# Scores of four heads a pass, probabilities turned by VectorE, and keys spread by ScalarE instead of by DMA

## Chip, core and metric

The kernel runs on one NeuronCore of a Trainium2 chip. A core has TensorE (PE in the profile; its weight loads are PEld), VectorE (DVE), ScalarE (ACT), GpSimd (POOL) and SyncE (SP, which here issues the transfers). Matmul results go to PSUM, eight banks of 512 float32 values in each of 128 partitions; all else is in SBUF. The metric is the device time of one execution, in microseconds.

## What is computed

The input `x` is 128 sequences of 32 tokens of 256 features. The reference, cut to what matters (`adaln` pools 8 blocks of 4 tokens, weights them by a softmax, adds a projection of the result to each token, and normalises the token):

```python
h = adaln(x)                                   # [128, 32, 256]
q, k, v = split(h @ W_attn + b_attn, 3)        # 32 heads of 8 features
scores = einsum('bhqd,bhkd->bhqk', q, k) / sqrt(8)
scores = where(causal, scores, -10000.0) + alibi
probs = softmax(scores, -1)                    # 32 x 32 for each head and sequence
x = x + (einsum('bhqk,bhkd->bhqd', probs, v) as [128, 32, 256]) @ W_proj + b_proj
out = x + ffn(gru(x))                          # GRU: 32 steps in sequence, 128 sequences at once
```

All of it is float32. The attention part takes the first 258 us of the profiled execution, and the GRU with the feed-forward layer the rest.

## The kernel before

**Tiling.** Four sequences of 32 tokens fill 128 partitions and make a tile; there are NT = 32 tiles, in NG = 8 groups of GT = 4. The main loop has one `tile_step(g, i)` for each tile n = 4g + i, on each engine in its own written order, with semaphores between the engines. An engine works strictly in its order; so a wait at the head of its queue holds all behind it. A step here begins where TensorE starts the scores of tile n + 1.

**What one step does, in TensorE's order.** For i = 0 it first transposes the normalised tokens of the next group (L1231). Then `scores(n+1)` (L1327), `transpose_attn(n-1)` (L1363: the attention output of tile n-1, to `ps_m`), `transpose_probs(n)` (L1340: eight 128x128 transposes of the probabilities, to `ps_t`), `project_out(n-1)` (L1371), the work for the next group (i = 0: keys, i = 1: queries, L1267; i = 2: values, L1276), and `probs_v(n)` (L1351).

**Scores.** 8 heads of 8 features lie in 64 partitions. A query tile of 64 partitions x 32 tokens stands against `kbd`, in which the keys of each of the 8 heads stand in columns of their own, zero in the partitions of the other heads: 16 matmuls of 64 x 32 by 256 columns, which the trace shows as 32 instructions. `kbd` is set to zero once (L462, GpSimd); then ScalarE writes the keys of a group densely to `kn` (`k_chunk`, L621), and SyncE spreads them with 16 transfers a group (`load_k`, L380).

**Softmax.** VectorE masks (`softmax_mask`, L955, 2 halves of 512 columns) and takes the maxima (`softmax_max`, L963). The maximum is subtracted from the first half by VectorE (L969) and from the second by GpSimd (L531). ScalarE takes the exponential (L637), and after TensorE's transposes it copies the probabilities out of PSUM (`probs_out`, L570, `pT`). VectorE divides by the row sums (`normalise`, L976 and L980), TensorE transposes the result, and ScalarE copies it out (`attn_out`, `oT`), for which `project_out` waits. VectorE adds the product to `xf` (`residual`, L992); for the last tiles but one (`BY_POOL`) ScalarE copies it out (`projection_out`, L652, `xo`) and GpSimd adds it (L539).

**Tokens of the group after next.** In step i = 2 VectorE adds the projection (L877), takes statistics (L913, L921), GpSimd turns them into 1/sigma (`inverse_std`, L469 to L475), and in step i = 3 ScalarE normalises four tiles (`normalise_tokens`, L599), which TensorE transposes at the head of the next group's first step.

## Time and profile before

| | us |
|---|---|
| median of the runs | 445.61 (443.76 to 445.76, 3 runs) |
| the profiled execution's own time | 445.15 |
| its span in the trace | 443.3 |
| TensorE busy | 423.8 (96%) |
| VectorE busy | 326.1 (74%) |
| ScalarE busy | 236.4 (53%) |
| GpSimd busy | 93.2 (21%) |

The span is what the trace covers; 1.85 us of the execution lie outside of it. Busy time is a sum over the whole span and says nothing of order: an engine of 53% can still be the one that another waits for. The timeline rows give a start and a length in us, merged where instructions of one kind follow each other; the length of a merged row reaches to the modelled end of its last instruction, so it overlaps the next row a little, and spacing is best read from start to start. A row of a group by line gives the count, the busy time in us, the mean length of one in ns, and the idle time of the engine just before them. Where an instruction follows another at once, the two lengths overlap by about 0.1 us.

### The profile page before, as it was taken

Reading aid. Unit: us, or ns where it says so; the run is one execution under the profiler, and the core shown is the slowest. Engines: PE = TensorE matmul, PEld = TensorE weight load, DVE = VectorE, ACT = ScalarE, POOL = GpSimd, SP = SyncE. Lnnn points to the kernel's source line nnn. Section 1 sums busy time; section 2 is a strip of 40 time slices with the busy share of each in tenths; the row PEclk is TensorE's granted clock in tenths of the full one; section 3 lists DMA queues with packets and bytes.
Section 4 is the critical chain, followed back from the end, with each engine's and each line's share of the span. In section 5 each row is a group of like instructions: output and inputs, shape, how many; then the busy total and the mean of one; then the engine's idle time right before and its main releaser. Section 6 shows DMA issues by size and latency. Waiting matters only on the chain.

```text
span 443.3 us, 13432 instructions
## 1 busy us (share of the span) xinstructions
PE 423.8 (96%) x5448; PEld 350.9 (79%) x5448; DVE 326.1 (74%) x995; ACT 236.4 (53%) x553; POOL 93.2 (21%) x114
## 2 busy tenths in 40 slices
PE   8899999999999999999999899999999999999994
PEld 5656687786877878778687698899999999999984
DVE  3587888798888877879777844677776677777665
ACT  7355657566575675755666753444444444444341
POOL 7663142432132221322235500000000000000000
PEclk9999999999999999999999999999999999999999
DMA  7942413223133141231213000001000000000001
GB/s 289 394 183 70 135 40 100 70 61 109 35 90 96 50 120 39 86 95 53 74 33 92 27 1 2 0 2 47 20 31 24 25 24 26 25 24 25 24 25 71
DMA packets 34268, 30.36 MB, mean 68 GB/s; under 512 B 4128, under 2 KB 29344, under 8 KB 34208
## 3 DMA queue, kind: packets, MB, share of 16 engines
q1 hardware_dynamic: 34208, 29.51, 20.5%
q8 instruction: 43, 0.70, 0.7%
q14 instruction: 17, 0.14, 0.1%
HBM read 16.92 MB, written 8.39 MB: 57 GB/s over the span
## 4 chain that ended last, share of the span: by engine, by line
PE 75%; DVE 15%; ACT 4%; issue 3%; POOL 1%; DVEq 0%; ACTq 0%; POOLq 0%
PE ps_a L1267 10%; PE ps_s L1432 7%; PE ps_t L1432 6%; PE ps_o L1432 6%; PE ps_s L1327 6%; PE ps_s L1488 5%; PE ps_t L1488 5%; PE ps_a L1488 4%; PE ps_t L1340 4%; PE ps_m L1371 4%; PE ps_m L1488 4%; PE ps_o L1351 3%; PE ps_m L1363 3%; DVE mx L963 2%; ACT y L599 2%
## 5 line engine op out<-in xcount | busy, mean ns | idle before, releaser
L531 POOL TENSOR_TENSOR sc<-masked,mx 128x512 f32<-128x512 f32 x32 | 45.7, 1429 | 143.3 <-DVE mx L963 143.3
L955 DVE COPY_PREDICATED masked<-kst,ps_s 128x512 f32<-128x512 int32 x64 | 44.1, 736 | 6.1 <-PE ps_s L1327 5.8
L1267 PE MATMUL ps_a<-yT_r,w_qkv_r 128*128 128x512 f32 x180 | 46.0, 403 | 1.3 <-DVE yT_r L936 0.9
L754 ACT ACTIVATE zg<-ps_t,brz 128x128 f32<-128x128 f32 x64 | 20.1, 365 | 39.6 <-PE ps_t L1432 37.3
L963 DVE TENSOR_REDUCE mx<-masked 128x16 f32<-128x512 f32 x64 | 40.5, 674 | 0.0
L1267 PEld LDWEIGHTS ps_a<-yT_r,w_qkv_r 128*128 128x128 f32 x180 | 32.6, 188 | 9.6 <-issue 2.8
L637 ACT ACTIVATE sc<-sc 128x512 f32<-128x512 f32 x64 | 37.3, 621 | 4.2 <-DVE sc L969 2.9
L1101 DVE SCALAR_TENSOR_TENSOR rg<-ps_o,vec,rg 128x128 f32<-128x128 f32 x64 | 19.5, 346 | 24.8 <-PE ps_o L1432 23.8
L570 ACT ACTIVATE pT<-ps_t 128x512 f32<-128x512 f32 x64 | 34.9, 595 | 4.5 <-PE ps_t L1340 3.4
L1327 PE MATMUL ps_s<-kbd,qn 64*32 64x256 f32 x1024 | 36.3, 382 | 0.8 <-issue 0.8
L1432 PEld LDWEIGHTS ps_s<-hT,w_hh 128*128 128x128 f32 x256 | 33.1, 191 | 4.9 <-DVE hT L1119 2.8
L1432 PE MATMUL ps_s<-hT,w_hh 128*128 128x128 f32 x256 | 34.4, 277 | 1.3 <-DVE hT L1119 1.0
L1371 PE MATMUL ps_m<-oT,w_p 128*128 128x128 f32 x256 | 34.3, 277 | 0.5 <-ACT oT L570 0.5
L1432 PE MATMUL ps_o<-hT,w_hh 128*128 128x128 f32 x256 | 33.8, 275 | 0.0
L1432 PE MATMUL ps_t<-hT,w_hh 128*128 128x128 f32 x256 | 33.8, 275 | 0.0
L1340 PE MATMUL ps_t<-kst,sc 128*128 128x128 f32 x256 | 33.6, 273 | 0.2 <-issue 0.2
L754 ACT ACTIVATE rg<-ps_s,brz 128x128 f32<-128x128 f32 x64 | 20.1, 365 | 24.6 <-PE ps_s L1432 24.6
L570 ACT ACTIVATE h_r<-hT 128x256 fp32r<-128x256 f32 x32 | 13.4, 417 | 35.7 <-DVE hT L1119 35.7
L1371 PEld LDWEIGHTS ps_m<-oT,w_p 128*128 128x128 f32 x256 | 31.1, 192 | 0.9 <-ACT oT L570 0.7
L1432 PEld LDWEIGHTS ps_t<-hT,w_hh 128*128 128x128 f32 x256 | 31.2, 192 | 0.1
L1432 PEld LDWEIGHTS ps_o<-hT,w_hh 128*128 128x128 f32 x256 | 31.1, 192 | 0.0
L1340 PEld LDWEIGHTS ps_t<-kst,sc 128*128 128x128 f32 x256 | 28.8, 141 | 1.0 <-issue 0.8
(159 smaller groups left out, 827.2 us busy)
## 6 DMA issues: line engine op xcount, KB each, us to landing
xf<-in_x_feat SPq DMA_DIRECT2D x8, 512.0 KB, 9.5
xg<-in_x_tok SPq DMA_DIRECT2D x8, 512.0 KB, 5.1
kbd<-kn SPq DMA_DIRECT2D x128, 32.0 KB, 1.9
v_dram<-vn SPq DMA_DIRECT2D x16, 256.0 KB, 2.5
vbd<-v_dram SPq DMA_DIRECT2D x64, 64.0 KB, 2.1
out_feat<-ost SPq DMA_DIRECT2D x16, 256.0 KB, 2.0
w_qkv<-in_wqkv SPq DMA_DIRECT2D x1, 768.0 KB, 9.7
w_ih<-in_wih SPq DMA_DIRECT2D x1, 768.0 KB, 13.3
```

What stands on the lines that cost most here:

```text
L531: nc.gpsimd.tensor_tensor(shifted, kept, m.unsqueeze(2).to_broadcast([P, NH // 2, S]), ALU.subtract).then_inc(sc_sub[1], 1)
L570: return nc.scalar.activation(dst, src, ACT.Copy)
L637: nc.scalar.activation(part, part, ACT.Exp).then_inc(sc_exp, 1)
L754: nc.scalar.activation(dst[:, c, :], gate_part(gate, c, t), ACT.Sigmoid, bias=brz[:, b0 + c:b0 + c + 1]).then_inc(done, 1)
L955: nc.vector.copy_predicated(kept, keep.unsqueeze(1).to_broadcast([P, NH // 2, S]), ps_s[:, h * 512:(h + 1) * 512].rearrange("p (h k) -> p ...
L963: nc.vector.tensor_reduce(m, kept, axis=AX_X, op=ALU.max).then_inc(sc_max, 1)
L1267: last = nc.tensor.matmul(bank, w_qkv_r[a][:, c, first_col + m * P:first_col + (m + 1) * P], yT_r[b][:, c, :], start=(a == b == c == 0), s ...
L1327: last = nc.tensor.matmul(ps_s[b * S:(b + 1) * S, out_cols], qn[rows, g % 2, c, cols], kbd[rows, c, :, cols], start=True, stop=True, tile_ ...
L1340: last = nc.tensor.transpose(ps_t[:, col:col + P], sc[:, p, col:col + P], ident)
L1371: last = nc.tensor.matmul(ps_m[:, E + m * P:E + (m + 1) * P], w_p[:, c, m * P:(m + 1) * P], oT[:, c, :], start=(c == 0), stop=(c == C - 1))
L1432: last = nc.tensor.matmul(dst, w_hh[:, c, col + m * P:col + (m + 1) * P], old[:, c, :], start=c == 0 and (first or (which is None and m == ...
L1488: last = nc.tensor.matmul(dst, w_r[a][:, c, col:col + P], rhs_r[b][:, c, :], start=first, stop=(c == C - 1 and a == 1), skip_group_check=True)
```

## The change

**Scores.** Four heads, not eight, stand down the partitions: a query tile is 32 partitions x 32 tokens, and `kbd` holds KH = 4 versions of the keys, each with three of four rows zero. For each sequence and chunk, four matmuls of 32 x 32 by 128 columns are issued, one for each quarter of the rows, each to another quarter of the columns of the array, and to another 32 partitions of the same PSUM bank. A tile has 32 such matmuls; they signal once for the tile, not once for each half. The scores of a sequence now have queries and keys in 32x32 blocks.

**Probabilities.** Because of this, VectorE can transpose them in 32x32 blocks from `sc` to `pT` in SBUF (`transpose_probs` on VectorE, two instructions of 128x512). TensorE's eight transposes and ScalarE's two copies of a tile go.

**Keys.** `k_chunk` writes `kbd` straight out of PSUM with four ScalarE copies for each of the two chunks, each with a scale (1 or 0 for each partition) and a bias (the key bias, or 0). `kn`, the zeroing of `kbd` and the 16 transfers a group go; `kbd` is doubled. Queries and values go to other PSUM banks, and some waits with them.

**Moved.** GpSimd subtracts the maximum in both halves. ScalarE copies out the projection for all tiles but the last, and GpSimd adds it; `inverse_std` comes ahead of that addition. The exponentials of tile n are taken in step n, one ahead of `attn_out` and one behind it, not at the end of step n-1. VectorE takes the maxima after its transposes, and the statistics of tokens after the maxima.

```diff
-RH = 2
-KH = P // RH // 8
 NQ = NH // HG
-HW = NQ // 2
+KH = NQ // C
...
-BY_POOL = range(NT - GT, NT - 1)
+BY_POOL = range(NT - 1)
...
+    quad_row = np.arange(P)[:, None] % KH == np.arange(KH)
...
-            kbd = attention_only.enter_context(nc.sbuf_tensor("kbd", [P, C, KH, GC], F32))
+            kbd = attention_only.enter_context(nc.sbuf_tensor("kbd", [P, 2, C, KH, GC], F32))
...
-            def load_k(k, half):
-                cols = slice(half * TH * P, (half + 1) * TH * P)
-                for h in range(KH):
-                    sp.dma_start(kbd[h:P:KH, :, h, cols], kn[h:P:KH, :, cols]).then_inc(k_in[half], DMA)
...
-                sp.wait_ge(k_out, 2 * g + 4)
-                sp.wait_ge(sc_mm, 8 * g + 4)
-                load_k(g + 1, 0)
-                sp.wait_ge(sc_mm, 8 * g + 8)
-                load_k(g + 1, 1)
...
-            nc.gpsimd.memset(kbd[:, :, :, :], 0.0).then_inc(zeroed, 1)
...
-                _, kept, shifted, m = halves(n % 2)[1]
-                pool.wait_ge(sc_max, 2 * n + 2)
-                nc.gpsimd.tensor_tensor(shifted, kept, m.unsqueeze(2).to_broadcast([P, NH // 2, S]),
-                                        ALU.subtract).then_inc(sc_sub[1], 1)
+                for h, kept, shifted, m in halves(n % 2):
+                    pool.wait_ge(sc_max, 2 * n + h + 1)
+                    nc.gpsimd.tensor_tensor(shifted, kept, m.unsqueeze(2).to_broadcast([P, NH // 2, S]),
+                                            ALU.subtract).then_inc(sc_sub, 1)
...
+                    if i == 2 and g + 2 < NG:
+                        inverse_std(g + 2)
                     if n - 1 in BY_POOL:
                         residual(n - 1, (n - 1) // GT, (n - 1) % GT)
                     if i == 1 and g + EARLY < NG:
                         block_sums(g + EARLY)
-                    if i == 2 and g + 2 < NG:
-                        inverse_std(g + 2)
...
-                if m == 0 and k >= 1:
-                    for half in range(GH):
-                        act.wait_ge(k_in[half], KH * DMA * k)
-                nc.scalar.activation(kn[:, m, :], ps_a[:, m * GC:(m + 1) * GC], ACT.Identity,
-                                     bias=b_qkv[:, C + m:C + m + 1], scale=1.0).then_inc(k_out, 1)
+                if m == 0 and k >= 2:
+                    act.wait_ge(sc_mm, GT * (k - 1))
+                for j in range(KH):
+                    nc.scalar.activation(kbd[:, k % 2, m, j, :], ps_a[:, m * GC:(m + 1) * GC], ACT.Identity,
+                                         bias=bk[:, m, j:j + 1], scale=quad_row[:, j:j + 1]).then_inc(k_out, 1)
...
-            def softmax_exp(n, p):
-                for h in range(2):
-                    act.wait_ge(sc_sub[h], n + 1)
-                    part = sc[:, p, h * 512:(h + 1) * 512]
-                    nc.scalar.activation(part, part, ACT.Exp).then_inc(sc_exp, 1)
-            def probs_out(n):
-                for h in range(2):
-                    act.wait_ge(pt_mm, 2 * n + h + 1)
-                    act.wait_ge(pv_mm, n)
-                    copy_out(pT[:, h * HW:(h + 1) * HW, :].rearrange("p q n -> p (q n)"),
-                             ps_t[:, h * 512:(h + 1) * 512]).then_inc(pt_out, 1)
+            def softmax_exp(n, p, h):
+                act.wait_ge(sc_sub, 2 * n + h + 1)
+                part = sc[:, p, h * 512:(h + 1) * 512]
+                nc.scalar.activation(part, part, ACT.Exp).then_inc(sc_exp, 1)
...
+                softmax_exp(n, n % 2, 0)
                 if i == 0 and not last_group:
                     round_y(g + 1, 0)
                     round_y(g + 1, 1)
                 if n > 0:
                     attn_out(n - 1)
-                probs_out(n)
+                softmax_exp(n, n % 2, 1)
+                if n - 1 in BY_POOL:
+                    projection_out(n - 1)
                 if i == 0 and not last_group:
                     k_chunk(g + 1, 0)
...
-                if n - 1 in BY_POOL:
-                    projection_out(n - 1)
-                if n + 1 < NT:
-                    softmax_exp(n + 1, (n + 1) % 2)
...
-                        dve.wait_ge(sc_sub[h], n)
-                    dve.wait_ge(sc_mm, 2 * n + h + 1)
+                        dve.wait_ge(sc_sub, 2 * n + h - 1)
+                    dve.wait_ge(sc_mm, n + 1)
...
-            def softmax_shift(n, p):
-                _, kept, shifted, m = halves(p)[0]
-                dve.wait_ge(sc_max, 2 * n + 1)
-                nc.vector.tensor_tensor(shifted, kept, m.unsqueeze(2).to_broadcast([P, NH // 2, S]),
-                                        ALU.subtract).then_inc(sc_sub[0], 1)
+            def transpose_probs(n, p):
+                dve.wait_ge(pv_mm, n)
+                for h in range(2):
+                    cols = slice(h * 512, (h + 1) * 512)
+                    dve.wait_ge(sc_exp, 2 * n + h + 1)
+                    nc.vector.transpose(pT[:, cols], sc[:, p, cols]).then_inc(pt_out, 1)
...
+                if i == 0 and g + 1 < NG:
+                    rest_of_y(g + 1)
                 if n + 1 < NT:
                     softmax_mask(n + 1, (n + 1) % 2)
-                if i == 0 and g + 1 < NG:
-                    rest_of_y(g + 1)
                 if norm_ahead and i == 2:
                     add_proj(g + 2, ps_a)
                 if i == 0 and g == 2:
                     cond_scores(3)
+                if i == 0 and g in (0, 2):
+                    cond_shift(2 + g // 2)
+                transpose_probs(n, n % 2)
                 if i == 1 and g in (0, 2):
                     keep_weights(2 + g // 2)
                 if norm_ahead and i == 1:
                     select_blocks(g + 2)
+                if n + 1 < NT:
+                    softmax_max(n + 1, (n + 1) % 2)
...
                     token_stats(g + 2)
-                if n + 1 < NT:
-                    softmax_max(n + 1, (n + 1) % 2)
-                    softmax_shift(n + 1, (n + 1) % 2)
-                if i == 0 and g in (0, 2):
-                    cond_shift(2 + g // 2)
...
-                bank = ps_a[:, m * GC:(m + 1) * GC]
+                bank = (ps_a if done is k_mm else ps_t)[:, m * GC:(m + 1) * GC]
...
-                pe.wait_ge(k_in[i // 2], KH * DMA * (g + 1))
+                pe.wait_ge(k_out, C * KH * (g + 1))
                 pe.wait_ge(q_out, C * (g + 1))
                 if not first:
                     pe.wait_ge(sc_out, 2 * n)
-                for c in range(C):
-                    for r in range(RH):
-                        rows = slice(r * P // RH, (r + 1) * P // RH)
-                        for b in range(TB):
-                            cols = slice(i * P + b * S, i * P + (b + 1) * S)
-                            out_cols = slice((r * C + c) * KH * S, (r * C + c + 1) * KH * S)
-                            last = nc.tensor.matmul(ps_s[b * S:(b + 1) * S, out_cols], qn[rows, g % 2, c, cols],
-                                                    kbd[rows, c, :, cols], start=True, stop=True,
-                                                    tile_position=(r * P // RH, b * S))
-                        if c == C - 1:
-                            last.then_inc(sc_mm, 1)
-            def transpose_probs(n, p, first=False):
-                for h in range(2):
-                    pe.wait_ge(sc_exp, 2 * n + h + 1)
-                    if not first:
-                        pe.wait_ge(pt_out, 2 * n - 1 + h)
-                    for q in range(HW):
-                        col = (h * HW + q) * P
-                        last = nc.tensor.transpose(ps_t[:, col:col + P], sc[:, p, col:col + P], ident)
-                    last.then_inc(pt_mm, 1)
+                for b in range(TB):
+                    cols = slice(i * P + b * S, i * P + (b + 1) * S)
+                    for c in range(C):
+                        out_col = score_column(c * KH, b)
+                        for r in range(HG):
+                            rows, head = slice(r * S, (r + 1) * S), (r + c) % HG
+                            last = nc.tensor.matmul(
+                                ps_s[head * S:(head + 1) * S, out_col:out_col + KH * S], qn[rows, g % 2, c, cols],
+                                kbd[rows, g % 2, c, :, cols], start=True, stop=True,
+                                tile_position=(r * S, head * S))
+                last.then_inc(sc_mm, 1)
...
-                transpose_probs(n, n % 2, first=(n == 0))
```

**ScalarE, steps 12 and 13** (group 3, i = 0 and 1). `sc` are the scores, `oT` the attention output, `yT_r` the tokens, `kn` and `kbd` the keys, `qn` the queries. Before:

```order
L637 ACTIVATE sc<-sc 128x512 x2
L570 ACTIVATE yT_r<-ps_a 128x512 x2
L570 ACTIVATE oT<-ps_m 128x256
L570 ACTIVATE pT<-ps_t 128x512 x2
L621 ACTIVATE kn<-ps_a,b_qkv 128x512 x2
L637 ACTIVATE sc<-sc 128x512 x2
L570 ACTIVATE oT<-ps_m 128x256
L570 ACTIVATE pT<-ps_t 128x512 x2
```

Now:

```order
L626 ACTIVATE sc<-sc 128x512
L559 ACTIVATE yT_r<-ps_a 128x512 x2
L559 ACTIVATE oT<-ps_m 128x256
L626 ACTIVATE sc<-sc 128x512
L634 ACTIVATE xo<-ps_m,b_out 128x128 x2
L610 ACTIVATE kbd<-ps_a,bk,kst 128x512 x8
L626 ACTIVATE sc<-sc 128x512
L559 ACTIVATE oT<-ps_m 128x256
L626 ACTIVATE sc<-sc 128x512
L634 ACTIVATE xo<-ps_m,b_out 128x128 x2
L601 ACTIVATE qn<-ps_t,bq 128x512 x2
```

The two key copies have become eight, and the next step's exponential and `oT` stand behind them.

**TensorE, steps 12 and 13.** `ps_s` are the scores, `on` the divided attention output, `ps_t<-kst,sc` the transposes of the probabilities. Before:

```order
L1327 MATMUL ps_s<-kbd,qn 32x256 x16
L1363 MATMUL ps_m<-kst,on 128x128 x2
L1340 MATMUL ps_t<-kst,sc 128x128 x8
L1371 MATMUL ps_m<-oT,w_p 128x128 x4
L1267 MATMUL ps_a<-yT_r,w_qkv_r 128x512 x12
L1351 MATMUL ps_o<-vbd,pT 32x40 x32
L1327 MATMUL ps_s<-kbd,qn 32x256 x16
L1363 MATMUL ps_m<-kst,on 128x128 x2
L1340 MATMUL ps_t<-kst,sc 128x128 x8
```

Now:

```order
L1316 MATMUL ps_s<-kbd,qn 32x128 x32
L1346 MATMUL ps_m<-kst,on 128x128 x2
L1354 MATMUL ps_m<-oT,w_p 128x128 x4
L1249 MATMUL ps_a<-yT_r,w_qkv_r 128x512 x12
L1334 MATMUL ps_o<-vbd,pT 32x40 x32
L1316 MATMUL ps_s<-kbd,qn 32x128 x32
L1346 MATMUL ps_m<-kst,on 128x128 x2
L1354 MATMUL ps_m<-oT,w_p 128x128 x4
```

Nothing stands any more between the transposes of the attention output (`ps_m<-kst,on`) and the projection that needs ScalarE's copy of them (`ps_m<-oT,w_p`).

**GpSimd, around the step i = 2 of group 3.** `xf<-xo,xf` is the addition of the projection, `rstd` and `centre` are `inverse_std`. Before:

```order
L531 TENSOR_TENSOR sc<-masked,mx 128x512 x3
L469 TENSOR_TENSOR rstd<-mv,eps_t 128x4
L470 TENSOR_TENSOR centre<-mv,minus_one 128x4
L472 TENSOR_TENSOR rstd<-rstd,minus_half 128x4
L475 TENSOR_TENSOR centre<-centre,rstd 128x4
L531 TENSOR_TENSOR sc<-masked,mx 128x512 x4
```

Now:

```order
L520 TENSOR_TENSOR sc<-masked,mx 128x512 x2
L528 TENSOR_TENSOR xf<-xo,xf 128x4x32 x2
L520 TENSOR_TENSOR sc<-masked,mx 128x512 x2
L528 TENSOR_TENSOR xf<-xo,xf 128x4x32 x2
L520 TENSOR_TENSOR sc<-masked,mx 128x512 x2
L458 TENSOR_TENSOR rstd<-mv,eps_t 128x4
L459 TENSOR_TENSOR centre<-mv,minus_one 128x4
L461 TENSOR_TENSOR rstd<-rstd,minus_half 128x4
L464 TENSOR_TENSOR centre<-centre,rstd 128x4
L528 TENSOR_TENSOR xf<-xo,xf 128x4x32 x2
```

Two subtractions now stand ahead of `inverse_std`, and an addition behind it.

## Rows read from the trace of the kernel before

**Rows 1.** Busy time over group 3: PE, PEld, DVE, ACT, POOL; clock, DMA share:

```profile
130.87:158.48 27.61, 26.96 (x520) 21.55 (x519) 22.80 (x59) 17.41 (x34) 7.18 (x8) 1.00 0.29 81
```

**Rows 2.** TensorE in order of time, steps 12 to 15 (start, length, what):

```profile
130.87 1.09 PE L1327 MATMUL ps_s<-kbd,qn 64*32 64x256 f32 x32
131.90 0.44 PE L1363 MATMUL ps_m<-kst,on 128*128 128x128 f32 x2
132.17 1.04 PE L1340 MATMUL ps_t<-kst,sc 128*128 128x128 f32 x8
133.04 1.06 PE L1371 MATMUL ps_m<-oT,w_p 128*128 128x128 f32 x8
134.19 3.04 PE L1267 MATMUL ps_a<-yT_r,w_qkv_r 128*128 128x512 f32 x12
...
137.89 1.09 PE L1327 MATMUL ps_s<-kbd,qn 64*32 64x256 f32 x32
...
140.06 1.06 PE L1371 MATMUL ps_m<-oT,w_p 128*128 128x128 f32 x8
...
145.15 1.09 PE L1327 MATMUL ps_s<-kbd,qn 64*32 64x256 f32 x32
...
152.43 1.14 PE L1327 MATMUL ps_s<-kbd,qn 64*32 64x256 f32 x32
...
158.48 1.09 PE L1327 MATMUL ps_s<-kbd,qn 64*32 64x256 f32 x32
```

**Rows 3.** ScalarE in order of time, steps 12 and 15:

```profile
132.37 0.38 ACT L570 ACTIVATE oT<-ps_m 128x256 f32<-128x256 f32 x1 [0.24 <-PE ps_m L1363]
...
135.86 0.69 ACT L621 ACTIVATE kn<-ps_a,b_qkv 128x512 f32<-128x512 f32 x1 [1.97 <-PE ps_a L1267]
...
155.67 2.06 ACT L599 ACTIVATE y<-y,centre,rstd 128x256 f32<-128x256 f32 x4
```

**Rows 4.** Groups by line, ScalarE (busy us, mean ns of one, idle before):

```profile
L637 ACT ACTIVATE sc<-sc 128x512 f32<-128x512 f32 x64 | 37.3, 621 | 4.2 <-DVE sc L969 2.9 <-POOL sc L531 1.2
L570 ACT ACTIVATE pT<-ps_t 128x512 f32<-128x512 f32 x64 | 34.9, 595 | 4.5 <-PE ps_t L1340 3.4
...
L599 ACT ACTIVATE y<-y,centre,rstd 128x256 f32<-128x256 f32 x32 | 16.7, 595 | 4.2 <-DVE centre L906 3.1 <-POOL centre L475 1.2
...
L570 ACT ACTIVATE x_r<-xf 128x256 fp32r<-128x256 f32 x32 | 11.2, 402 | 2.1 <-DVE xf L992 2.1
...
L652 ACT ACTIVATE xo<-ps_m,b_out 128x128 f32<-128x128 f32 x6 | 1.9, 366 | 0.8 <-PE ps_m L1371 0.8
```

**Rows 5.** Groups by line, GpSimd:

```profile
L539 POOL TENSOR_TENSOR xf<-xo,xf 128x128 f32<-128x128 f32 x6 | 3.0, 529 | 1.8 <-ACT xo L652 1.8
```

**Rows 6.** VectorE in order of time, steps 12 and 14:

```profile
132.11 1.37 DVE L955 COPY_PREDICATED masked<-kst,ps_s 128x512 f32<-128x512 int32 x2
...
148.84 1.40 DVE L913 BATCH_NORM_STATS2 st<-y 128x6 f32<-128x256 f32 x4
150.15 1.27 DVE L963 TENSOR_REDUCE mx<-masked 128x16 f32<-128x512 f32 x2
```

**Rows 7.** GpSimd in order of time, step 14 to 15:

```profile
151.50 1.43 POOL L531 TENSOR_TENSOR sc<-masked,mx 128x512 f32<-128x512 f32 x1 [8.18 <-DVE mx L963]
...
154.34 0.20 POOL L475 TENSOR_TENSOR centre<-centre,rstd 128x4 f32<-128x4 f32 x1
```

**Rows 8.** ScalarE in order of time, the first key copies:

```profile
30.77 1.26 ACT L621 ACTIVATE kn<-ps_a,b_qkv 128x512 f32<-128x512 f32 x2 [1.55 <-PE ps_a L1254]
```

**Rows 9.** Groups by line, TensorE, the scores:

```profile
L1327 PE MATMUL ps_s<-kbd,qn 64*32 64x256 f32 x1024 | 36.3, 382 | 0.8 <-issue 0.8
```

**Rows 10.** TensorE, scores of tiles 30 and 31, last probabilities times values:

```profile
243.86 1.09 PE L1327 MATMUL ps_s<-kbd,qn 64*32 64x256 f32 x32
...
248.73 1.09 PE L1327 MATMUL ps_s<-kbd,qn 64*32 64x256 f32 x32
...
256.20 0.80 PE L1351 MATMUL ps_o<-vbd,pT 128*32 128x40 f32 x64
```

84 lines of the change are left out of this document (47 added, 37 removed).

## The prediction

> **What bounds the kernel now.** I read the busy times first, then the timelines of one group of four steps in the middle of the attention part, and last who waits for whom there. The change touches only the attention part (258 of 443 us); the GRU part stays as it is. In group 3 TensorE is busy for 26.96 of 27.61 us, VectorE for 22.80, ScalarE for 17.41, GpSimd for 7.18 [rows 1]: TensorE bounds it. The starts of the scores cut the group into steps of 7.02, 7.26, 7.28 and 6.05 us [rows 2]. The first three are TensorE's own work. The fourth is a chain: `y` is normalised by ScalarE 10.52 us after the start of step 14 (155.67 - 145.15, [rows 2, 3]), and TensorE can begin the next group's scores 2.81 us later. ScalarE and GpSimd have slack as sums, but they stand in strict order, and the change puts work on both where TensorE waits for what is queued behind it.
>
> **TensorE's saving.** Eight transposes a tile go: 0.87 us from L1340's start to L1371's, and L1340 starts 0.27 behind L1363 [rows 2]. But these 0.87 us cover something. `project_out` needs `oT`, which ScalarE copies from 0.47 to 0.85 us after L1363 starts [rows 2, 3]. Without the transposes `project_out` starts no earlier than 0.90 behind L1363, where it now starts 1.14 behind. So the saving is 0.24 us a step, not 0.87.
>
> **Scores.** Now 32 instructions of 64 rows and 256 columns take 1.03 us from start to start of what follows. After the change there are twice as many of half the columns on a quarter of the rows, the same sum of columns. One lasts 0.38 us, so that 32 of them in 1.03 us overlap strongly [rows 2, 9]. Eight places of the array are used now (64*32 pieces, two by four), and eight are used then (the four of one chunk and the four of the other). I take 1.03 again; below, 0.8 if the finer pieces overlap better; above, twice as much if only the four of one chunk run at once. VectorE's mask gets one signal for the tile instead of the first half's: +0.16, an estimate from the mask starting 1.24 behind the scores [rows 2, 6].
>
> **Transfers and zeroing.** The 16 transfers a group and the memset of `kbd` go. TensorE's idle time before all scores is 0.8 us in sum, none of it put down to a DMA [rows 9], so the gain is zero to 0.8; I take 0.
>
> **Keys on ScalarE: the first big term.** Eight copies of 128x512 out of PSUM with a scale and a bias for each partition, where there were two with a bias. No row shows that copy. A plain copy of this size takes 0.595 us; an activation of 256 columns with both scalars takes 0.595 against 0.402 without [rows 4], so both cost 0.19 and one copy is 0.79, a following one 0.10 less (four `y` take 2.06 in a row, [rows 3]). Eight: 0.79 + 7 x 0.69 = 5.6 us. The low end is the spacing of copies with a bias only, 0.57 ([rows 8]: 1.26 - 0.69), so 4.7.
> Where it lies: in step i = 0, counted from its start, L1363 starts at 1.03, `project_out` at 1.93, the key matmuls at 2.80 (now there is a wait of 0.28: L1267 starts 1.15 behind L1371, which needs 0.87), the first key copy 1.67 later at 4.47 [rows 2, 3], the last ends at 10.05. The step itself is 1.03 + 0.90 + 4.85 - 0.28 = 6.50 (now 7.02). In step i = 1, ScalarE has still to do the exponential (0.62, spacing 0.52, [rows 4]) and then `oT`, which ends at 10.85. So `project_out` starts at 10.89, that is 4.39 into step i = 1, while TensorE could have started at 1.93. From there to the next step are 5.09 us (145.15 - 140.06, [rows 2]): step i = 1 takes 9.48, now 7.26. Both steps: 15.98 against 14.28, **+1.70** a group. This is the wait that the change adds; queued behind it on TensorE are the queries, `probs_v` and the next scores.
>
> **VectorE and GpSimd: the second big term.** A transpose of 128x512 has no row. It is one pass over 512 columns like the maximum, 0.59 apart in [rows 6]; I take 0.60 each, 0.3 as the low and 1.2 as the high end. The Trainium skill, VectorE: DVE Perf Modes, has 58 + 512 cycles at 0.96 GHz for a pass from SBUF to SBUF, an estimate of 0.59 us; no run here shows it yet.
> VectorE loses the subtraction and the addition and gains 1.2 us of transposes a step, so its sum stays near 23 of some 30 us. What matters is the chain to `y`. In step i = 2 the first maximum ends now at 5.59 (150.15 + 0.59 - 145.15); then +0.16 for the mask, +1.20 for the transposes put before it, -1.31 for the statistics put behind it [rows 6]: 5.64. GpSimd starts 0.17 later and subtracts twice: 1.39 + 1.43, to 8.63; `inverse_std` takes 1.62 (from the end of its neighbour to 154.54, [rows 7]), to 10.25; the addition of the projection, two of 0.53 [rows 5], to 11.27. Only then may ScalarE copy the next projection out (two of 0.37 [rows 4], 0.63 in sum), and behind that in its queue stands `y`: 11.95, where it is 10.52 now. So i = 2 and 3 together take 14.76, now 13.33: **+1.43** in groups 2 to 5. In groups 0 and 1 TensorE's block products fill most of that gap already: +0.5 each, an estimate. Groups 6 and 7 have no such chain.
>
> **Ends.** At the start the key copies begin at 30.77 [rows 8] and end some 4.3 us later; they delay the projection of group 1 and its tokens. Following the same queues, tile 2's scores come 1.9 later (bounds 0 and 4.3), and step 1 costs 1.3 more for its share of the ScalarE wait. In the last group there is no projection work; a step is 4.87 now [rows 10] and becomes a loop: mask of a half 0.63 (which waits for GpSimd to be done with it), two transposes 1.2, maximum 0.59, 0.17, two subtractions 2.82: 5.41, and I take 5.45 with the hand-overs. Two such steps +1.2. From the scores of tile 31 to its `probs_v` are now 7.47 us; then the loop's wait ends at 2.8, and mask, transposes, maximum and subtractions at 8.2; exponential 0.62, transpose 0.6 and the hand-overs: 9.65, **+2.2**.
>
> **Sum.** Six groups x 1.70 = 10.2; step 1 1.3; start 1.9; 4 x 1.43 = 5.7; 2 x 0.5 = 1.0; end 3.4: +23.5. The profiled execution took 445.15 us, 0.46 less than the median of the runs: 468.7 in its terms, **469** in the median's.
>
> **Rivals.** *Scores at half rate, or transposes at twice the price.* Half rate is +1.03 in i = 0 and in i = 2 (the rest is hidden by ScalarE's wait), so 2.1 x 7 and 4 in the last group: +18, 487. Transposes of 1.2: +1.2 in the chain to `y` of six groups and in four last steps: +12, 481. The finer pieces and the missing row speak for it, the equal sum of columns against. 0.13.
> *The row quarters take turns.* Now the two row halves write two banks; then four row quarters write one bank at a time. If they had to take turns, two instructions would be in flight, not eight: +3.1 a tile in about 18 places, +56, 525. Against it: they write other partitions, and today's pieces of one bank that write other partitions do overlap [rows 9]. 0.03. The Trainium skill, TensorEngine Tiling (Array Packing), Restrictions and Gotchas, says that different row tiles cannot access the same PSUM bank simultaneously; by it 525 would be nearest. [...]
> *Not slower.* One mechanism: ScalarE gets through the key copies before `oT` is wanted. `oT` is wanted at 6.50 + 1.50 = 8.0, less 0.52 for the exponential, so the eight must fit between 4.47 and 7.5: under 0.38 us each. Then step i = 1 saves 0.24 like the others, about 0.8 a group; if the chain to `y` keeps its 10.52 too, 7 x 0.8 = -5.5: 440. A slower chain with fast copies is 452. No copy of 512 columns in the trace is under 0.59 long. 0.14, most of it for what I have not seen.
> *The forecast*, one mechanism with sizes as above: 0.70. It reaches from 457 (copies 0.57 apart, transposes 0.3) to about 480.
>
> **Numbers.** A measurement of this kernel tells about 0.5% from no change. Faster by more 0.10, within 0.04, slower 0.86. The range takes in the forecast's bounds and most of the first rival: 455 to 486.
>
> **What would show it.** Right: ScalarE's eight key copies in one row of some 5.6 us, behind it `oT`, and TensorE idle for about 2.5 us before the first `project_out` after them; `y` some 12 us behind the start of step i = 2; GpSimd busy for over 80 us more; the GRU part unchanged. Wrong: the copies 0.5 apart or less; scores over 1.3 us from start to start; a transpose off 0.6; `oT` waiting for TensorE, not for ScalarE's queue.

## Result and profile after the change

The changed kernel takes 476.72 us (median of four runs, 476.66 to 483.66) where the kernel before takes 445.65 (median of four runs). The medians stand at 1.070 to 1; the ratio over all runs is 1.0746, 95% interval 1.0646 to 1.0846. The longest run, 483.66, had a mean granted clock of 0.945, the three others 0.967 to 0.970. The profiled execution took 476.66 us, span 474.9. The forecast was 469 with a range from 455 to 486: right in sign and inside the range, 8 us under the time.

The page of the kernel after, its busy times and two of its rows by slice (40 equal slices of the span):

```profile
span 474.9 us, 14885 instructions
...
PE 416.6 (88%) x6216; PEld 346.2 (73%) x6216; DVE 329.5 (69%) x972; ACT 251.0 (53%) x593; POOL 134.3 (28%) x201
...
PE   8898797788788877977878769999999999999995
...
PEclk9998999999889889999997998999999999999999
```

Two things stand out beside [rows 1]. TensorE, busy for 26.96 of 27.61 us before, now has gaps in the whole attention part (mostly sevens and eights up to slice 24). And its granted clock is below full in several slices. The second was nowhere in my sum.

The new or changed groups, by line (busy us, mean ns of one, idle before):

```profile
L520 POOL TENSOR_TENSOR sc<-masked,mx 128x512 f32<-128x512 f32 x64 | 66.3, 1056 | 122.6 <-DVE mx L945 122.6
L953 DVE STREAM_TRANSPOSE pT<-sc 128x512 f32<-128x512 f32 x64 | 42.5, 691 | 9.2 <-ACT sc L626 9.1
L610 ACT ACTIVATE kbd<-ps_a,bk,kst 128x512 f32<-128x512 f32 x64 | 43.8, 782 | 8.8 <-PE ps_a L1249 7.2
L1316 PE MATMUL ps_s<-kbd,qn 32*32 32x128 f32 x2048 | 38.8, 276 | 1.9 <-issue 1.9
```

TensorE in order of time over one group in which the clock held (start, length, what, idle before). These answer [rows 2]; the scores' rows cut it into steps i = 1, 2, 3 of group 4:

```profile
184.66 1.15 PE L1316 MATMUL ps_s<-kbd,qn 32*32 32x128 f32 x64
185.74 0.44 PE L1346 MATMUL ps_m<-kst,on 128*128 128x128 f32 x2
188.94 1.16 PE L1354 MATMUL ps_m<-oT,w_p 128*128 128x128 f32 x8 [2.76 <-ACT oT L559]
...
194.14 1.14 PE L1316 MATMUL ps_s<-kbd,qn 32*32 32x128 f32 x64
...
200.81 1.15 PE L1316 MATMUL ps_s<-kbd,qn 32*32 32x128 f32 x64
202.84 0.44 PE L1346 MATMUL ps_m<-kst,on 128*128 128x128 f32 x2 [0.88 <-DVE on L963]
203.76 1.16 PE L1354 MATMUL ps_m<-oT,w_p 128*128 128x128 f32 x8 [0.47 <-ACT oT L559]
205.39 0.79 PE L1334 MATMUL ps_o<-vbd,pT 128*32 128x40 f32 x64 [0.48 <-DVE pT L953]
...
208.28 0.98 PE L1316 MATMUL ps_s<-kbd,qn 32*32 32x128 f32 x52
```

ScalarE in the same group; this answers [rows 3]:

```profile
182.63 5.46 ACT L610 ACTIVATE kbd<-ps_a,bk,kst 128x512 f32<-128x512 f32 x8 [0.77 <-PE ps_a L1249]
187.94 0.67 ACT L626 ACTIVATE sc<-sc 128x512 f32<-128x512 f32 x1
188.46 0.42 ACT L559 ACTIVATE oT<-ps_m 128x256 f32<-128x256 f32 x1
...
205.47 2.07 ACT L588 ACTIVATE y<-y,centre,rstd 128x256 f32<-128x256 f32 x4
```

The picture that was forecast is there: eight key copies in one row of 5.46 us, behind them the exponential and `oT`, and TensorE idle for 2.76 us in front of `project_out`, whose matmuls start 4.28 us into step i = 1 (forecast 4.39). The step takes 194.14 - 184.66 = 9.48 us, the forecast to the hundredth; that is partly chance, since `project_out` starts 0.11 us sooner than forecast and what follows it takes 5.20 us, 0.11 more. Over the whole span TensorE waits 25.7 us for `oT` now.

What was not forecast is the clock. TensorE by itself, in windows of 1 us, in group 2's step i = 1 and in group 4's (window, busy, granted clock, DMA share, GB/s):

```profile
120.00:121.00 1.00, 0.23 (x2) 1.00 0.00 0
121.00:122.00 1.00, 0.00 (x0) 1.00 0.00 0
122.00:123.00 1.00, 0.78 (x4) 0.69 0.00 0
123.00:124.00 1.00, 1.00 (x7) 0.50 0.00 0
124.00:125.00 1.00, 1.00 (x4) 0.50 0.00 0
125.00:126.00 1.00, 1.00 (x5) 0.60 0.00 0
126.00:127.00 1.00, 1.00 (x6) 1.00 0.00 0
187.00:188.00 1.00, 0.00 (x0) 1.00 0.00 0
188.00:189.00 1.00, 0.06 (x1) 1.00 0.00 0
189.00:190.00 1.00, 1.00 (x9) 1.00 0.00 0
190.00:191.00 1.00, 1.00 (x6) 1.00 0.00 0
```

Behind the wait of group 2 (1.99 us, after one of 0.52) the granted clock is 0.50, the lower of the two levels (1.2 of 2.4 GHz), until 125.8. In that stretch TensorE works more slowly: `project_out` shows a length of 1.96 us, and 1.16 in group 4. The step takes 11.18 us. Behind the wait of 2.76 us in group 4 the clock stays full. Steps i = 1 were 9.46, 11.18, 11.02, 9.48, 9.47 and 12.04 us in groups 1 to 6: the clock fell in three of six. It fell in other places too: at the start (from 40.5 to 43.9 us), in steps i = 3 of groups 2 and 3, and in the tail. In those two steps TensorE had stood still just before, with nothing to wait for that the profile shows (it puts such time down to `issue`): for 1.37 us inside the scores in group 2, and in group 3 here:

```profile
172.17 0.41 PE L1346 MATMUL ps_m<-kst,on 128*128 128x128 f32 x2 [1.90 <-issue]
```

### The profile page after: what moved, and what is told of

It reads as the page before. It is cut to its first block, busy times and chain, and to the rows that moved or that the text cites. A ratio compares the mean times of both kernels' runs of the same rounds, so it can differ in the third digit from the quotient of the medians.

```text
span 474.9 us, 14885 instructions
## 1 busy us (share of the span) xinstructions
PE 416.6 (88%) x6216; PEld 346.2 (73%) x6216; DVE 329.5 (69%) x972; ACT 251.0 (53%) x593; POOL 134.3 (28%) x201
## 4 chain that ended last, share of the span: by engine, by line
PE 65%; ACT 15%; DVE 13%; issue 5%; POOL 1%; DVEq 0%; POOLq 0%; ACTq 0%
ACT kbd L610 8%; PE ps_s L1417 7%; PE ps_t L1417 6%; PE ps_o L1417 6%; PE ps_m L1354 6%; PE ps_t L1249 5%; PE ps_s L1472 5%; PE ps_s L1316 5%; PE ps_t L1472 4%; PE ps_a L1472 4%; PE ps_m L1472 3%; DVE pT L953 3%; PE ps_o L1334 2%; PE ps_a L1249 2%; ACT y L588 2%
## 5 line engine op out<-in xcount | busy, mean ns | idle before, releaser
L520 POOL TENSOR_TENSOR sc<-masked,mx 128x512 f32<-128x512 f32 x64 | 66.3, 1056 | 122.6 <-DVE mx L945 122.6
L1354 PE MATMUL ps_m<-oT,w_p 128*128 128x128 f32 x256 | 40.4, 305 | 25.7 <-ACT oT L559 25.7
L953 DVE STREAM_TRANSPOSE pT<-sc 128x512 f32<-128x512 f32 x64 | 42.5, 691 | 9.2 <-ACT sc L626 9.1
L610 ACT ACTIVATE kbd<-ps_a,bk,kst 128x512 f32<-128x512 f32 x64 | 43.8, 782 | 8.8 <-PE ps_a L1249 7.2
L1316 PE MATMUL ps_s<-kbd,qn 32*32 32x128 f32 x2048 | 38.8, 276 | 1.9 <-issue 1.9
L1334 PEld LDWEIGHTS ps_o<-vbd,pT 128*32 128x32 f32 x2048 | 23.4, 116 | 14.6 <-issue 13.6
L1316 PEld LDWEIGHTS ps_s<-kbd,qn 32*32 32x32 f32 x2048 | 29.3, 105 | 5.4 <-issue 4.1
L634 ACT ACTIVATE xo<-ps_m,b_out 128x128 f32<-128x128 f32 x62 | 19.4, 364 | 25.8 <-PE ps_m L1354 25.8
L528 POOL TENSOR_TENSOR xf<-xo,xf 128x128 f32<-128x128 f32 x62 | 31.6, 534 | 0.8 <-ACT xo L634 0.8
L1334 PE MATMUL ps_o<-vbd,pT 128*32 128x40 f32 x2048 | 27.2, 210 | 5.2 <-DVE pT L953 5.2
```

The lines of the kernel that those rows point to most:

```text
L520: nc.gpsimd.tensor_tensor(shifted, kept, m.unsqueeze(2).to_broadcast([P, NH // 2, S]), ALU.subtract).then_inc(sc_sub, 1)
L610: nc.scalar.activation(kbd[:, k % 2, m, j, :], ps_a[:, m * GC:(m + 1) * GC], ACT.Identity, bias=bk[:, m, j:j + 1], scale=quad_row[:, j:j + ...
L953: nc.vector.transpose(pT[:, cols], sc[:, p, cols]).then_inc(pt_out, 1)
L1316: last = nc.tensor.matmul(ps_s[head * S:(head + 1) * S, out_col:out_col + KH * S], qn[rows, g % 2, c, cols], kbd[rows, g % 2, c, :, cols], ...
L1334: last = nc.tensor.matmul(ps_o[32 * b:32 * b + 32, q * 40:(q + 1) * 40], pT[:, prob_block(q, b)], vbd[:, :, i // TH, b, col:col + HD], sta ...
L1354: last = nc.tensor.matmul(ps_m[:, E + m * P:E + (m + 1) * P], w_p[:, c, m * P:(m + 1) * P], oT[:, c, :], start=(c == 0), stop=(c == C - 1))
```

## Where the 31.6 us lie

From the starts of the scores in both traces, step by step, in us (the profiled executions, spans 474.9 and 443.3):

| part | before | after | difference | forecast |
|---|---|---|---|---|
| start of the trace to the scores of tile 2 | | | +3.9 | +1.9 |
| step 1 (group 0, i = 1) | 7.79 | 8.99 | +1.2 | +1.3 |
| group 0, i = 2 and 3 | 14.28 | 14.99 | +0.7 | +0.5 |
| i = 0 and 1 of groups 1 to 6 | 87.44 | 103.52 | +16.1 | +10.2 |
| of these groups 1, 4, 5 (clock held) | 42.86 | 48.38 | +5.5, 1.84 each | 1.70 each |
| i = 2 and 3 of groups 1 to 6 | 78.37 | 86.11 | +7.7 | +6.2 |
| of these groups 4 and 5 (clock held) | 26.68 | 28.29 | 0.81 each | 1.43 each |
| last two whole steps | 9.68 | 9.53 | -0.1 | +1.2 |
| scores of tile 31 to the end of its `probs_v` | 8.28 | 9.41 | +1.1 | +2.2 |
| from there to the end (GRU part) | 186.33 | 187.24 | +0.9 | 0 |
| sum | | | +31.5 | +23.5 |

So there is a term that I lacked (the clock), and others that were too large (`y`, the last group, the tail).

The start needs a closer look. ScalarE's first key copies in the changed kernel:

```profile
32.09 5.46 ACT L610 ACTIVATE kbd<-ps_a,bk,kst 128x512 f32<-128x512 f32 x8 [1.54 <-PE ps_a L1236]
```

They begin 1.3 us later than before [rows 8], which is not their own doing; in the profiles of the changed kernel and of the twelve kernels below this moment lies anywhere from 31.2 to 32.6. From there to the scores of tile 2 are 22.98 us, before 20.40. Here the clock was low from 40.5 to 43.9; in four of the kernels below, with a full clock from the key copies to tile 2 (the two with six extra matmuls, `y` first, half of the keys on GpSimd), it is 21.8. So of the 3.9 us, by this estimate, 1.4 belong to the eight copies, 1.2 go with the clock, and 1.3 come before either.

## Experiments

The theories, as the expectations name them. A: the key copies in one row on ScalarE hold back `oT`, and with it `project_out` and all that is queued behind it. B: TensorE's idle stretches bring its clock down, and that costs time by itself. C, against A: VectorE's transposes and GpSimd's two subtractions hold the step, and `oT` is late because of them. D: GpSimd's subtraction took 1.43 us before only because VectorE's ran beside it. E: in steps i = 3 `y` waits for nothing but its place in ScalarE's queue.

All times are medians of four runs, but for the last kernel. The kernel before ran beside each set: 446.68 with the first four kernels, 445.93 with `y` first, with the keys on GpSimd, and with the two kernels that change TensorE's order in steps i = 0 and 1; 445.68 with both (`y` first and the extra matmuls) and with the two that have half of the keys on GpSimd; 445.22 with the last. So a difference between kernels of two sets is uncertain by about 1 us.

**Second four key copies moved into the next step.**

```diff
                 if i == 0 and g in (0, 2):
                     cond_exp(2 + g // 2)
-                if i == 0 and not last_group:
-                    k_chunk(g + 1, 1)
                 if i == 1 and not last_group:
+                    k_chunk(g + 1, 1)
                     q_chunk(g + 1, 0)
```

> Edit: of ScalarE's eight key copies in step i = 0 the second four are moved into step i = 1, behind oT, the exponentials and the projection's copy. Nothing else. Theory A (the eight copies in one row hold back oT, and through it project_out and all that is queued behind it): steps i = 1 fall from 9.48 to about 7.1 us, six groups x 2.4 = -14; with the 2.8 us waits gone TensorE also stays at its upper clock level (theory B below), another -8: about 454 us, and at least 462 if the clock falls all the same. Theory C (the time is in VectorE's transposes and GpSimd's two subtractions, and oT comes late because of them): steps i = 1 stay over 9 us, 475.

Measured: 457.70 us, ratio to before 1.0256 (1.0217 to 1.0294); 19 us less than the changed kernel. Steps i = 1 are 6.9 to 8.5 us, TensorE's wait for `oT` falls to less than half:

```profile
PE ps_m L1353 <- ACT oT L559: 12.2, 24, 1.1
PE ps_m L1345 <- DVE on L962: 9.9, 13, 0.9
```

Theory A holds: nothing was changed but the place of four copies in ScalarE's queue. (The 19 us include the clock: in this trace it fell in none of the steps i = 1.) Theory C (VectorE and GpSimd hold the step) would have left steps i = 1 over 9 us. It is 3.7 us over what I expected, and the second row says where: steps i = 2 went from 6.68 to 7.65. The chain shows in the trace of this kernel. ScalarE and VectorE around the start of a step i = 2 (212.58):

```profile
209.13 2.79 ACT L610 ACTIVATE kbd<-ps_a,bk,kst 128x512 f32<-128x512 f32 x4
211.78 1.29 ACT L601 ACTIVATE qn<-ps_t,bq 128x512 f32<-128x512 f32 x2
212.92 0.38 ACT L559 ACTIVATE proj_r<-ps_a 48x256 fp32r<-48x256 f32 x1
```

```profile
213.34 0.42 DVE L847 TENSOR_TENSOR proj_r<-ps_a,proj_r 16x256 fp32r<-16x256 f32 x1 [2.72 <-ACT proj_r L559]
213.78 0.36 DVE L958 RECIPROCAL rden<-ps_o 128x32 f32<-128x32 f32 x1
214.18 0.42 DVE L962 TENSOR_TENSOR on<-ps_o,rden 128x256 f32<-128x256 f32 x1
```

The four copies in their new place hold back the rounding of `proj_r`. VectorE waits 2.72 us for it, and what is queued behind on VectorE is the normalising that TensorE's transposes need. The queue's delay was made smaller and passed on. In the changed kernel VectorE waits 2.46 us for the same rounding, but that wait ends 0.22 us before step i = 2 begins, inside the time in which TensorE is late anyway.

**Work for TensorE in the wait, no wait removed.**

```diff
+                if i == 1 and not last_group:
+                    pe.wait_ge(v_out, 2 * (g + 1))
+                    for _ in range(6):
+                        nc.tensor.matmul(ps_t[:, 0:E], ident, w_p[:, 0, :], start=True, stop=True)
                 if n > 0:
                     project_out(n - 1)
```

> Edit: six extra TensorE matmuls of 128x256 (into a free half of ps_t, results unused) ahead of project_out in the steps i = 1 of groups 0 to 6, where TensorE otherwise waits some 2.8 us for oT. No wait is removed. Theory B (TensorE's idle stretches bring its clock down to the lower level for about 3.5 us at a time, and that is what the sum of the prediction lacked): granted clock 1.00 in all of the attention part's steps i = 1, those steps 9.48 in every group, about 468 us (-8). Rival (the clock falls for other reasons, or the lower clock costs nothing since TensorE waits anyway): steps of 11 to 12 us remain, 477. If the six matmuls outlast the wait, steps i = 1 get longer than 9.48.

Measured: 468.28 us, 8.4 us less than the changed kernel, with 42 extra matmuls. The same window of the trace, 118 to 126 us, with the extra matmuls and without (busy PE, PEld, DVE, ACT, POOL; granted clock), first with, then without:

```profile
118.00:126.00 8.00, 7.47 (x91) 6.25 (x68) 5.55 (x15) 5.81 (x12) 3.35 (x5) 1.00 0.01 2
```

```profile
118.00:126.00 8.00, 5.49 (x82) 4.54 (x67) 5.74 (x15) 5.31 (x11) 3.36 (x5) 0.79 0.01 2
```

Steps i = 1 are 9.46 to 9.48 in groups 1, 3, 4 and 5 and 9.63 in group 6, where they were up to 12.04 (in groups 0 and 2, which do more in this step, 10.1). ScalarE's row is as long as ever (5.46 us), and `project_out` starts as late: 4.28 us into the step of group 4. So the lower clock is a cost of its own, brought on by idle stretches of TensorE. Theory B holds, with its number (468 expected).

Step by step, the two profiled executions differ by 8.1 us, and not all of it is the clock behind this wait. In steps i = 1 of groups 2, 3 and 6 lie 1.1, 1.6 and 2.4 us, 5.0 in all, and beside the clock only a standstill of 0.25 us in group 6 differs there. In steps i = 3 of groups 2 and 3 lie 2.9 us; the low clock stood there behind the standstills of 1.37 and 1.90 us shown above, and in the kernel with the extra matmuls there is no such standstill, only a wait of 0.86 us for VectorE in the place of the second, so the two causes are not separated. The start is 1.3 us shorter before any extra matmul has run, and in group 0 the extra matmuls make step i = 1 1.1 us longer. The clock is not held everywhere: it fell once more in group 5's step i = 3 (7.96 us, not 7.47) and in the tail.

**Six of eight key copies left out from group 2 on.**

```diff
-                for j in range(KH):
+                for j in range(KH if k < 2 else 1):
                     nc.scalar.activation(kbd[:, k % 2, m, j, :], ps_a[:, m * GC:(m + 1) * GC], ACT.Identity,
-                                         bias=bk[:, m, j:j + 1], scale=quad_row[:, j:j + 1]).then_inc(k_out, 1)
+                                         bias=bk[:, m, j:j + 1], scale=quad_row[:, j:j + 1]
+                                         ).then_inc(k_out, 1 if k < 2 else KH)
```

> Edit: from group 2 of the batch on ScalarE makes one key copy for each chunk instead of four; the three other slots of each chunk keep the keys of groups 0 and 1, so that part of the computation (three quarters of the keys' spreading) is left out. Theory A: the four us that are left out lie wholly on the path in steps i = 1: 9.48 becomes about 7.0 in six groups, -15, and -8 from the clock: 453, hardly less than with the second four moved. Theory C: 475. If this comes out well below the kernel with the second four moved (by over 3 us), the copies cost time in step i = 0 or 1 even when oT does not stand behind them.

Measured: 456.24 us, 20.5 less than the changed kernel and 1.5 less than the kernel with the copies split. So with nearly no key copies at all the kernel would still be 10 us behind the kernel before. The copies behind the first two groups explain two thirds of the loss (with the clock that hangs on them). What stays are steps i = 3 of 7.47 us and more (8.3 in groups 0 to 2), the start, and a few steps i = 0 and 1 that are 0.5 to 1 us longer than the others, most of them with a standstill inside the scores (2.9 us in all). The 1.5 us to the kernel with the copies split are less than the 3 named in the expectation: no large cost of the copies shows beside that of their place in the queue.

**The first half's subtraction given back to VectorE.**

```diff
-                for h, kept, shifted, m in halves(n % 2):
-                    pool.wait_ge(sc_max, 2 * n + h + 1)
-                    nc.gpsimd.tensor_tensor(shifted, kept, m.unsqueeze(2).to_broadcast([P, NH // 2, S]),
-                                            ALU.subtract).then_inc(sc_sub, 1)
+                _, kept, shifted, m = halves(n % 2)[1]
+                pool.wait_ge(sc_max, 2 * n + 2)
+                nc.gpsimd.tensor_tensor(shifted, kept, m.unsqueeze(2).to_broadcast([P, NH // 2, S]),
+                                        ALU.subtract).then_inc(sc_sub[1], 1)
...
+                _, kept, shifted, m = halves(p)[0]
+                dve.wait_ge(sc_max, 2 * n + 1)
+                nc.vector.tensor_tensor(shifted, kept, m.unsqueeze(2).to_broadcast([P, NH // 2, S]),
+                                        ALU.subtract).then_inc(sc_sub[0], 1)
```

> Edit: the subtraction of the maximum of the first half is given back to VectorE, as in the kernel before; GpSimd does the second half alone. Transposes, keys, transfers stay as changed. Theory D (two engines' passes over SBUF with two inputs slow each other: GpSimd's subtraction took 1.43 us in the kernel before because VectorE's subtraction ran beside it, and 1.05 after): GpSimd's subtraction becomes 1.3 to 1.45 us again, VectorE's takes about 0.63 or more, GpSimd's busy time falls by some 20 to 25 us, not by 33. Rival (1.43 was the place or the queue of the kernel before): GpSimd's stays at 1.05. The time: within 474 to 479 either way in theory A, since steps i = 1 hang on ScalarE's copies; the last group's steps about 0.3 shorter or longer.

Measured: 487.38 us (487.07 without the longest of the four runs, 494.42), over 10 more than the changed kernel. GpSimd's subtraction, all of one form (min, median, max ns), here and in the changed kernel:

```profile
L520 POOL TENSOR_TENSOR sc<-masked,mx x32: 1423/1428/1437, 45.1 to 294.1; 128x512 f32<-128x512 f32 x32
```

```profile
L520 POOL TENSOR_TENSOR sc<-masked,mx x64: 1045/1049/1497, 46.4 to 283.7; 128x512 f32<-128x512 f32 x64
```

and beside it VectorE's and GpSimd's subtraction of one tile:

```profile
205.72 0.69 DVE L951 TENSOR_TENSOR sc<-masked,mx 128x512 f32<-128x512 f32 x1
```

```profile
205.88 1.43 POOL L520 TENSOR_TENSOR sc<-masked,mx 128x512 f32<-128x512 f32 x1 [8.03 <-DVE mx L945]
```

Theory D holds: the 1.43 us that I took from [rows 7] for each of two subtractions belonged to GpSimd's pass beside one of VectorE's with two inputs from SBUF. Without that pass beside it, it takes 1.05 (one of 64 took 1.50). The Trainium skill, SBUF — State Buffer, Who interferes with whom, says that a VectorE instruction with two SBUF inputs contends with a GpSimd instruction that reads SBUF; the trace agrees, with +0.38 us for an overlap of 0.53. On the time I was wrong: I expected 474 to 479. The clock was 0.942 in the mean, steps i = 1 10.9 to 12.0 us in all six groups, and the wait for VectorE's normalising rose from 4.5 to 11.0 us. How much of the 10 us is the clock and how much VectorE's longer row was not separated.

**`y` before the projection's copy.**

```diff
+                if i == 3 and g + 2 < NG:
+                    normalise_tokens(g + 2)
                 if n - 1 in BY_POOL:
                     projection_out(n - 1)
...
-                if i == 3 and g + 2 < NG:
-                    normalise_tokens(g + 2)
```

> Edit: in steps i = 3 ScalarE normalises the next but one group's tokens (y) before it copies the projection out, instead of behind it. Nothing else. Theory E (of the chain to y the last link, the projection's addition on GpSimd, the wait of the projection's copy for it and that copy itself, is only an order in ScalarE's queue: y's own inputs are ready 1.65 us before y starts, at 203.82 against 205.47 in group 4): y starts some 1.3 us sooner, TensorE's transposes of y no longer wait (0.16 at a time and more), steps i = 3 7.47 become 7.0 to 7.1; six groups: -2.5, 474. Rival (the order changes nothing, since TensorE comes to y's transposes late anyway): 476 to 477.

Measured: 477.83 us, no gain; 474 was expected. And yet the step got shorter: steps i = 3 are 6.39 and 6.33 us in groups 4 and 5, not 7.47: 1.1 us. The gain went into the clock and into standstills. In this kernel steps i = 1 took 10.9 to 11.1 us in five of six groups (9.46 in group 4), where the changed kernel had three over 11, and one of its steps i = 0 10.1, with a standstill of 1.53 us inside the scores that the profile puts down to issuing.

**Both: `y` first and the extra matmuls.** The two diffs above together.

> Edits: y before the projection's copy in steps i = 3, and the six extra matmuls ahead of project_out in steps i = 1. With y moved alone, steps i = 3 became 6.35 instead of 7.47 in groups 4 and 5, but the time did not fall (477.8), since the clock was low in all steps i = 1 (11.0 us) where it had held in two groups before. Theory B: with the extra matmuls the clock holds, and the gain of y shows: 468.3 - 6 x 1.1 = 461.7. Rival (y's order gives nothing, and 6.35 was paid back elsewhere in the group): 468.

Measured: 462.19 us, 6.1 less than with the extra matmuls alone (expected 461.7); 1.0 of the 6.1 is the difference between the kernel before in the two sets. (With `y` alone the clock had held in one step i = 1, group 4's.) With the clock held, the gain of `y`'s order shows, and steps i = 3 are 6.33 in groups 2 to 5. The same edit is worth 0 us, or 5 to 6, by whether TensorE's wait is filled.

**Keys spread by GpSimd.** ScalarE copies a chunk out once with its bias (two copies a group), GpSimd masks:

```diff
+                    nc.gpsimd.tensor_scalar(kbd[:, k % 2, m, j, :], kn[:, m, :], quad_row[:, j:j + 1], None,
+                                            ALU.mult).then_inc(k_spread, 1)
```

> Edit: from group 1 on ScalarE copies a chunk of the keys out once, with its bias (two copies a group), and GpSimd spreads it by eight masked multiplications from SBUF to SBUF: three behind its work of step i = 0, five behind that of step i = 1, where it sat idle for 5.8 us in group 4. The same values reach TensorE. Theory A: as with six of the eight copies left out (456), if a multiplication of 128x512 on GpSimd takes some 1.0 us like its subtraction: eight fit into 3 + 5.8 us of idle time. From 454 to 458. Rival (GpSimd becomes the bound: the multiplications take 1.4 us each beside VectorE's passes, or push the subtraction of the maximum back): steps i = 1 or 2 get longer by up to 3 us, 465 to 475; VectorE's passes slowed by GpSimd's use of SBUF would show in their mean times.

Measured: 484.49 us, a miss; the rival was nearer and still too low. GpSimd's new group, and what TensorE's scores wait for:

```profile
L547 POOL TENSOR_SCALAR kbd<-kn,kst 128x512 f32<-128x512 f32 x56 | 86.7, 1563 | 0.0
```

```profile
PE ps_s L1337 <- POOL kbd L547: 22.4, 7, 5.0
```

One such multiplication takes 1.56 us, half as much again as the subtraction with two inputs (1.05), and it does so in every place (1552 to 1604 ns over all 56). Eight are 12.5 us in places with 9 us of room, and the clock fell too (0.945 in the mean).

**Split copies, `y` first, and TensorE's order changed.** In steps i = 0 and 1 half of the keys' or queries' matmuls stand between the transposes of the attention output and `project_out`:

```diff
+                if i < 2 and not last_group:
+                    work_ahead(g + 1, i, 0)
                 if n > 0:
                     project_out(n - 1)
```

> Edits: the second four key copies in step i = 1; y before the projection's copy; and in steps i = 0 and 1 TensorE runs the first half of the keys' or queries' matmuls between the two transposes of the attention output and project_out, where it waited 0.47 us for oT each time. Added: kernel with the second four moved 457.7; -2.5 for y; -0.47 x 13 = -6 for the waits: 449 to 450. Less is gained if the later projection copy holds the key copies back (then steps i = 2 stay 7.65 and i = 1 go up): 455.

Measured: 466.96 us, 9 more than with the split alone; a miss. Steps i = 0 and 1 fell to 6.3 and 6.4 us in many groups, as meant, but steps i = 2 went to 9.03 us in groups 1 and 3, and to 10.2 to 10.6 in the others, where the clock fell in the same step:

```profile
PE ps_m L1345 <- DVE on L962: 16.3, 9, 2.3
```

It is the chain of the first experiment again (`proj_r` behind the key copies, VectorE behind `proj_r`; VectorE idles 3.36 us there), now longer, since the projection's copy comes later and pushes the key copies back: in group 5 they start 2.08 us before step i = 2, and 3.45 us before it in the first experiment. **The same with the keys on GpSimd:**

> Edits: the keys spread by GpSimd from group 1 on, y before the projection's copy, and the first half of the keys' or queries' matmuls between the transposes of the attention output and project_out. If theory A holds and GpSimd has the room: 456 - 2.5 - 6 = 447 to 448, the time of the kernel before. If VectorE's row of a step (mask 1.36, transposes 1.29, maximum 1.24, normalising 0.8, the residue of y 1.3) is what is left as the bound in i = 0, steps i = 0 stay near 6.6 and the sum ends at 450. If GpSimd is the bound: 460 and over.

Measured: 481.82 us. The scores wait 30.5 us for GpSimd's multiplications, which hides what the two other edits do.

**Half of the keys on GpSimd, in the other form, and `y` first.**

```diff
+                for j in range(KH):
+                    nc.gpsimd.tensor_tensor(kbd[:, k % 2, 1, j, :], kn[:, :],
+                                            quad_row[:, j:j + 1].to_broadcast([P, GC]), ALU.mult
+                                            ).then_inc(k_spread, 1)
```

> Edits: the first chunk's four key copies stay on ScalarE; from group 1 on the second chunk is copied out once, and GpSimd spreads it by four multiplications with the mask as a second, broadcast operand (the form of its subtraction, 1.05 us, instead of the one that took 1.56), behind its work of step i = 1; y before the projection's copy. ScalarE's row is then five copies, 3.6 us: it ends at 8.1, oT is wanted at 8.0 less 0.5. Theory A: steps i = 1 about 7.2 to 7.4, i = 2 6.7 (the second chunk's copies no longer hold back the queries and the weights' rounding in i = 1), i = 3 6.4, sum of a group 26.9 against 27.6 before; with 4 us more at start and end: 447 to 450. Rival: the multiplications take 1.56 in this form too and fill GpSimd's idle 5.8 us (6.3): the subtraction comes late, steps i = 2 7.5, 455; if they wait for the copy or hold back the keys of the next group: 460.

Measured: 454.78 us, a miss by 5 to 8 us. The time is that of the rival (455), but not for its reason: the multiplication with the mask as a broadcast second operand takes what the subtraction takes:

```profile
L546 POOL TENSOR_TENSOR kbd<-kn,kst 128x512 f32<-128x512 f32 x28 | 28.3, 1041 | 0.0
```

Steps i = 1, 2, 3 of group 4 are 7.47, 6.68 and 6.33, about as expected. But steps i = 0 of groups 4 and 5 take 8.34 and 9.92 us, with standstills of 1.37 and 1.40 us inside the scores, the second followed by the low clock; step i = 3 of group 3 takes 7.72 with one of 1.63, and step i = 1 of group 6 9.75 with one of 1.20 and the low clock. **With the queries' first half ahead of `project_out` in steps i = 1 alone:**

> Edits: as the kernel with half of the keys on GpSimd and y first, and in steps i = 1 alone the first half of the queries' matmuls between the transposes of the attention output and project_out. Steps i = 1 were 6.43 instead of 7.17 where both had it (with the keys split over two steps). Expected 0.7 x 7 = 5 less than its twin: 442 to 445, level with or below the kernel before. Rival (TensorE's work in front of project_out delays the output's copy and with it GpSimd's addition and ScalarE's row, so that VectorE's normalising waits in i = 2, as it did in the kernel with the keys split): no gain or a loss of up to 5.

Measured: 452.71 us, ratio to before 1.015 (1.0103 to 1.0196); 2.1 less than its twin where 5 was expected, a miss. The best group of the trace, 4, takes 7.24 + 6.46 + 6.66 + 6.35 = 26.7 us, 0.9 less than the kernel before, and groups 1, 2, 3 and 5 take 28.2 to 30.6. Granted clock in two windows of TensorE:

```profile
192.00:198.00 6.00, 5.88 (x66) 0.72 0.45 134
198.00:204.00 6.00, 6.00 (x128) 1.00 0.01 3
```

The longest wait for `oT` is 1.3 us now, and the clock still falls, in or behind steps i = 3, where waits of 0.88, 0.47 and 0.49 us come one after another; in two groups a standstill inside the scores stands before the fall, of 1.66 and of 1.14 us, in group 5's step i = 3 none.

**All waits that are left filled.** Added to the last kernel:

```diff
+            def fill_wait(count):
+                for _ in range(count):
+                    nc.tensor.matmul(ps_t[:, 0:E], ident, w_p[:, 0, :], start=True, stop=True)
...
+                if i == 3 and not last_group:
+                    pe.wait_ge(v_out, 2 * g + 4)
+                    fill_wait(2)
                 if n > 0:
                     transpose_attn(n - 1)
...
+                if n > 0 and (i == 0 or i == 3 or last_group):
+                    fill_wait(1)
...
+                if i == 3 or last_group:
+                    fill_wait(2 if last_group else 1)
                 probs_v(n, g, i)
```

> Edits: as the kernel with half of the keys on GpSimd, y first and the queries' first half ahead of project_out in steps i = 1 (452.7), and extra TensorE matmuls of 128x256, some 0.43 us each, results unused, in the waits that are left: in steps i = 3 two ahead of the transposes of the attention output (wait 0.88), one ahead of project_out (0.47) and one ahead of probs_v (0.49); one ahead of project_out in steps i = 0 (0.47); one and two in the last group's steps (0.47, 0.9). In the profile of the kernel without them the granted clock fell to 0.7 to 0.8 of a stretch of 6 us in four groups behind steps i = 3. Theory B: it holds now; the steps that were 9.67, 8.65, 7.71, 7.80 and 7.24 go to 6.6 and 6.4, -8: 443 to 445, a little below the kernel before (445.7). Rival (the extra matmuls mostly delay what waits behind them, or the stalls inside the scores' row that the profile puts down to issuing remain and bring the clock down by themselves): 450 to 454.

Measured: 444.49 us (12 runs) beside 445.22 for the kernel before (17 runs): ratio 0.9982, 95% interval 0.9973 to 0.9991. The clock by slice, and TensorE over two steps of group 5 (i = 0 and 1; start, length, what):

```profile
PEclk9988999999999999999999999999999999999999
```

```profile
186.40 1.15 PE L1338 MATMUL ps_s<-kbd,qn 32*32 32x128 f32 x64
...
193.09 1.14 PE L1338 MATMUL ps_s<-kbd,qn 32*32 32x128 f32 x64
...
199.54 1.14 PE L1338 MATMUL ps_s<-kbd,qn 32*32 32x128 f32 x64
```

It is at 0.9 or more from the first group to the end, and groups 3, 4 and 5 take 26.08, 26.09 and 26.15 us where the kernel before takes 27.61 to 27.63. Of the five steps named in the expectation four fell as meant; the one of 7.80 (group 1, i = 3) stayed at 7.89. The standstills inside the scores are gone too, so that here as well the clock's share and theirs are not separated. The changed layout can be level with the kernel before, a fifth of a per cent ahead; of the kernels tried, only the one with the keys spread over two engines, two queues reordered and TensorE kept at work gets there. The gain of the groups goes into the start (tile 2's scores 3 us later), groups 0 and 1, and the last group and tail (1.75 us more in its three steps, 1.2 in the tail).

## The prediction, point by point

- **Key copies on ScalarE: right, in place and size.** 782 ns each against 0.79, the row 5.46 us against 5.6, step i = 1 9.48 against 9.48 (two errors of 0.11 us cancel), both steps +1.84 a group against +1.70 where the clock held. Moving four copies, and nothing else, gave 19 us back, the clock's share included.
- **TensorE's clock: a step that was missing.** I let TensorE idle for 2.5 us seven times and let it come back at full speed. [rows 1] shows clock 1.00 for a group in which TensorE hardly rests; I took the one for granted without the other. Filling the waits gave 8.4 us back, of which 5.0 lie in steps where hardly anything but the clock differs. With the clock nearly held the changed kernel takes 468.3: the forecast of 469 fits the case it described, and the time is that plus a term it left out. That is partly luck, since the errors in the next points cancel, and the time of 468.3 holds 1.1 us that the extra matmuls cost in group 0.
- **The chain to `y`: right mechanism, term mis-sized.** 0.81 a group where the clock held, forecast 1.43. The failed price is GpSimd's subtraction: "GpSimd starts 0.17 later and subtracts twice: 1.39 + 1.43", and two took 2.06 us. The row from which I took 1.43 was measured beside VectorE's subtraction, and the change removes just that. The transposes are 0.69 and 0.61 for a pair of 1.30 where I had 1.20. From the start of step i = 2 to `y` are 205.47 - 194.14 = 11.33 us; forecast 11.95, before 10.52.
- **Last group and tail: the same price.** Steps 4.74 against 5.45 forecast, because each holds two subtractions (0.77 less), tail +1.1 against +2.2.
- **Start: the mechanism about right, two terms missing.** +3.9 against +1.9. The eight first key copies take 5.46 against 1.26 before [rows 8], and about 1.4 of the 4.2 us reach the scores of tile 2; I had taken 1.9. The rest is the clock, 1.2, and 1.3 come before the copies begin, a time that differs by up to 1.4 us between kernels with the same work there.
- **Scores: right.** 1.08 us to the next row, against 1.03 taken. The first rival's half rate (487) and the row quarters that take turns (525) fall by this one number: 64 pieces with a mean length of 0.276 us fit into 1.08 us, where taking turns was to add 3.1. The Trainium skill, PSUM — Partial Sum Buffer, PSUM bank collisions raise a hardware error, lets two engines work in different quarters of one bank at once, but of TensorE's own row tiles it quotes the restriction that the skill's page TensorEngine Tiling (Array Packing), Restrictions and Gotchas, has too: not in one bank at the same time. No taking of turns shows here, where the row tiles write different quarters of the bank; the measurement decides.
- **Transposes at twice the price (481):** 0.69 us each, no.
- **Not slower (440):** needed copies under 0.38 us each; they are 0.67 apart ((5.46 - 0.78) / 7).
- **GpSimd busy for over 80 us more:** it was 41. 24 us of the gap are again the price of the subtraction (64 x 0.38). The rest was a wrong sum: at my own prices the subtractions add 46 and the additions 30, and the zeroing of `kbd`, 6.9 us before, goes, which makes 69. **GRU unchanged:** but for 0.9 us; the clock stood at 0.79 from 284 to 292 us, around its head and behind the waits of the tail; that this is the cause is not shown.

## What to carry over

When a change gives TensorE waits of some us inside a part where it was nearly always busy, add a term for its clock: look at the granted clock of the profile before, ask whether it holds because the engine never rests, and test it by putting useless matmuls into the wait. A price read from a row holds for its company as well as for its size: ask what ran beside it and whether the change leaves that in place. Work that is moved along an in-order queue delays whatever stands behind it next, so follow the second in the queue too, not only the one that was freed.

## What the runs showed of the hardware

- TensorE's granted clock fell to the lower level (0.50) behind or inside waits of 2.0 (after one of 0.5), 2.8 and 2.9 us in three of six groups and not behind 2.8, 2.8 and 2.1 (after one of 0.3) in the other three, in one and the same execution, and the steps then took 1.1 to 2.4 us longer than the same steps with the extra matmuls (11.18, 11.02 and 12.04 against 10.12, 9.47 and 9.63). It also fell in a group of waits of which none was over 0.9 us (group 5's step i = 3, with the six extra matmuls in steps i = 1: 0.87, 0.47 and 0.49 us). Six extra matmuls of 128x256 (2.8 us) in the long wait kept it at full there.
- GpSimd's pass over 128x512 with two inputs from SBUF takes 1.05 us, and 1.43 beside a pass of VectorE with two inputs from SBUF. GpSimd's multiplication by one scalar for each partition, with one input of that size, takes 1.56 us, more than the one with two inputs (1.04); as a multiplication by a broadcast second operand it does the same work in two thirds of the time.
- VectorE's block transpose of 128x512 (32-bit, SBUF to SBUF) takes 0.69 us, two in a row 1.30.
- ScalarE's copy of 128x512 out of PSUM with scale and bias for each partition takes 0.78 us, four in a row 2.79.
- Inside the scores' row of 64 pieces TensorE now and then stands still for 0.2 to 1.7 us with nothing that the profile shows to wait for (in all 0.8 us in the kernel before, 1.9 in the changed kernel, 5.6 in the kernel with half of the keys on GpSimd, none in the three kernels with extra matmuls). In four kernels one of 1.0 to 1.5 us stands before the same piece, the last 18 of the row in group 2's step i = 3. Several stand just before a fall of the clock. What they are stays open.
